# A graph network's one-hot build: which operand of the comparison comes from PSUM, and which from SBUF

## The chip, the cores and the metric

The kernel is one program on one core of a Trainium2 chip. The metric is the device time of that program in microseconds (us). The kernel before takes 4377.04 us, the median of three runs (4375.05 to 4377.4).

## The reference

What is computed is a message-passing layer with batch norm, a residual and a layer norm, and then a weighted graph convolution with the same again. There are 12,500 nodes of 256 features and 212,500 edges, sorted by destination.

```python
def _L0_gnn_ref(h, edge_index, edge_attr, W1, b1, W2, b2, gamma, beta, eps_gin):
    agg = jax.ops.segment_sum(h[src], dst, num_segments=N)
    z = (1.0 + eps_gin) * h + agg
    z = jax.nn.relu(z @ W1 + b1) @ W2 + b2
    z = (z - mean(z, 0)) * jax.lax.rsqrt(var(z, 0) + BN_EPS) * gamma + beta
    return z + h

def _L1_gnn_ref(x, edge_row, edge_col, edge_val, weight):
    gathered = edge_val[:, None] * x[edge_col]
    support = jax.ops.segment_sum(gathered, edge_row, num_segments=N_NODES)
    return jax.nn.relu(support @ weight)

x = _layernorm(x + _L0_gnn_ref(x, [src, dst], ...))
x = _layernorm(x + _L1_gnn_ref(x, src, dst, edge_weight, weight))
```

## The kernel before

The 12,500 nodes are 98 tiles of 128. The 212,500 edges are 831 pairs of chunks; a chunk is 128 edges, one on each partition. The program has two long stages. The first (up to about 2116 us of the trace) computes the segment sum and the two dense products of the first layer, and beside them sorts the edges for the second layer. The second (from about 2320 us) is the weighted sum over the sorted edges.

**The first stage, engine by engine.**

- POOL (GpSimd) fetches the rows of `x` that the edges name, with one indirect DMA for each chunk (`gather`, L552), so two for a pair and 1664 in all. They go into a ring of 32 pairs. Each reads 128 row numbers, one on each partition, from the SBUF tensor `idx`. Before every fourth pair POOL waits (`s_entered`) until PE has used the pair that stood in that place of the ring. After every eighth pair it copies 8 pairs of self weights (L565).
- SP passes landed pairs on eight at a time: it waits for the DMA semaphore of a quarter of the ring and raises `s_landed` by 8 (L458), 104 times in all. PE looks at `s_landed` twice in a tile, ahead of the first four pairs of the tile and ahead of the rest.
- DVE (VectorE) builds for each tile j the one-hot matrices that assign the edges of a chunk to the 128 nodes of the tile (`ones_of_tile`, L899, in the inner function `equal`). Element (edge, n) is 1 where n + 128 j equals the edge's destination. It does so three times for a tile: for the pair shared with the tile before (`shared_of`, 256 elements a partition), for up to eight pairs (`heads_of`, 2048) and for the last pair (`last_of`, 256). The text calls these three the trio of a tile. A loop for tiles with more pairs stands between the first two; no tile of this data enters it.
- PE (TensorE) multiplies these one-hots with the gathered rows into the tile's sum (L1293 for the shared pair, L1283 for the others; four matmul records of the trace are one pair), and runs the dense products of earlier tiles in between.
- Between the trios DVE sorts: one block of 18 pairs for every two tiles, with `members`, `keyed`, `places` and `take`. In the order of a block: members, half of keyed, the trio of tile 2k+1, the other half of keyed, statistics, places, take, the trio of tile 2k+2. Before a trio DVE loads ten registers from a table (L379) and waits until PE has finished the tile before the previous one (`s_acc`).

**The comparison at L899** is one SCALAR_TENSOR_TENSOR, `(in0 + scalar) == in1`. `in0` is `p_iota`, the numbers 0 to 127 as floats, which stand in PSUM and are repeated for every chunk; `scalar` is the tile's first node, one float on each partition (`tile_base`); `in1` is `dstT` in SBUF, one destination for each edge, each held for 128 elements. `p_iota` also serves L881 and L884 of the sort.

`dstT` is written by ScalarE out of PSUM at the start (L1590), and is read besides by L771 and L778 of the sort and by L930, which finds self loops.

Of the kernel before, what the change touches and what calls it, by code (L numbers as in the profile page):

```python
# [6 lines left out]
P = 128  # L7
# [24 lines left out]
BIG = 1 << 20  # L32
# [22 lines left out]
def gnn(nc, x, src, dst, edge_weight, w1, b1, w2, b2, gamma, beta, eps_gin, w3, lists, stage_dram, z_dram, x1_dram, out):  # L55
# [29 lines left out]
    with ctx:  # L85
        def sb(name, shape, dt):
            return ctx.enter_context(nc.sbuf_tensor(name, shape, dt))
# [42 lines left out]
        parts_i = sb("parts_i", [P, 2, COLS], i32)  # L130
        current = sb("current", [P, 2, COLS], f32)
        tile_base = sb("tile_base", [P, NT], f32)
        self_next = sb("self_next", [P, RING, 2], f32)
        ranks_f = sb("ranks_f", [P, THIRDS + 1, NB1], f32)
        slot_is = sb("slot_is", [P, 2, WIDTH, SLOTS], f32)
# [502 lines left out]
        def _(dve):  # L638
# [22 lines left out]
            setup(nc.vector.tensor_copy(sweep_f[:, :], sweep_i[:, :]))  # L661
            sync()
            setup(nc.vector.tensor_scalar(ident[:, :], iota_f[:, 0:P], part_f[:, 0:1], None, ALU.is_equal))
            setup(nc.vector.tensor_scalar(after_bf[:, :], iota_f[:, 0:P], part_f[:, 0:1], None, ALU.is_gt))
            setup(nc.vector.tensor_scalar(run_offset[:, :], part_f[:, :], float(SLOTS), None, ALU.mult))
            setup(nc.vector.memset(ones_bf[:, :], 1.0))
# [96 lines left out]
            def members(k):  # L763

                some = ds(k * SUPER, SUPER)
                src_k = srcT[:, some, :].rearrange("p r c -> p (r c)")
                dst_k = dstT[:, some, :].rearrange("p r c -> p (r c)")
                self_k = selfT[:, some, :].rearrange("p r c -> p (r c)")
                nc.vector.tensor_scalar(bucket_i[:, :], src_k, 8, None, ALU.arith_shift_right).then_inc(s_sort, 1)
                nc.vector.tensor_scalar(local_i[:, :], src_k, BUCKET - 1, None, ALU.bitwise_and).then_inc(s_sort, 1)  # L770
                nc.vector.tensor_scalar(pad[:, :], dst_k, float(BIG), None, ALU.is_ge).then_inc(s_sort, 1)  # L771
                after(k, 3)
                nc.vector.scalar_tensor_tensor(out=pad[:, :], in0=self_k, scalar=0.0, in1=pad[:, :],
                                               op0=ALU.not_equal, op1=ALU.max).then_inc(s_sort, 1)
                after(k, 4)
                nc.vector.scalar_tensor_tensor(out=bucket_f[:, :], in0=pad[:, :], scalar=64.0, in1=bucket_i[:, :], op0=ALU.mult, op1=ALU.add).then_inc(s_sort, 1)
                nc.vector.scalar_tensor_tensor(out=p_bucket, in0=pad[:, :], scalar=64.0, in1=bucket_i[:, :], op0=ALU.mult, op1=ALU.add).then_inc(s_sort, 1)
                nc.vector.scalar_tensor_tensor(out=key[:, :], in0=dst_k, scalar=float(BUCKET),  # L778
                                               in1=local_i[:, :], op0=ALU.mult, op1=ALU.add).then_inc(s_sort, 1)
                after(k, 7)  # L780
                nc.vector.tensor_tensor(p_same, p_bucket.rearrange("p (q a) -> p q a", q=THIRDS).unsqueeze(3).to_broadcast([P, THIRDS, SPAN, SPAN]),
                                        bucket_f[:, :].rearrange("p (q b) -> p q b", q=THIRDS).unsqueeze(2).to_broadcast([P, THIRDS, SPAN, SPAN]),
                                        ALU.is_equal).then_inc(s_sort, 1)
                nc.vector.tensor_tensor(member, p_bucket.unsqueeze(2).to_broadcast([P, COLS, NBK]),  # L784
                                        iota_f[:, 0:NBK].unsqueeze(1).to_broadcast([P, COLS, NBK]), ALU.is_equal).then_inc(s_sort, 1)
                after(k, 9)
                nc.vector.tensor_tensor(p_same, p_same, before_mask[:, :, :].unsqueeze(1).to_broadcast([P, THIRDS, SPAN, SPAN]),
                                        ALU.mult).then_inc(s_sort, 1)
                of_thirds = member.rearrange("p (q c) j -> p q c j", q=THIRDS)
                quarter = SPAN // 4  # L790
                with nc.allow_low_precision(reason="counts up to 12 are whole in bfloat16"):
                    nc.vector.tensor_tensor(half_sum, of_thirds[:, :, 0:2 * quarter, :], of_thirds[:, :, 2 * quarter:SPAN, :],
                                            ALU.add).then_inc(s_sort, 1)
                    after(k, 11)
                    nc.vector.tensor_tensor(half_sum[:, :, 0:quarter, :], half_sum[:, :, 0:quarter, :], half_sum[:, :, quarter:2 * quarter, :],
                                            ALU.add).then_inc(s_sort, 1)
                    after(k, 12)
                    nc.vector.tensor_tensor(row_total[:, :, 0:NBK], half_sum[:, :, 0, :], half_sum[:, :, 1, :], ALU.add).then_inc(s_sort, 1)
                    after(k, 13)
                    nc.vector.tensor_tensor(row_total[:, :, 0:NBK], row_total[:, :, 0:NBK], half_sum[:, :, 2, :], ALU.add).then_inc(s_member, 1)  # L800
                dve.wait_ge(s_member, k + 1)
                stand(dve)
# [88 lines left out]
            def ones_of_tile(j, bank):  # L891

                new, head, m4, m2, _, _, _, shared, off, sweep = entry(dve, j)
                counted = sweep * RING + off
                base = tile_base[:, j:j + 1] if isinstance(j, int) else tile_base[:, ds(j, 1)]

                def equal(to, at, n):
                    at = nc.s_assert_within(at, 0, ROWS - n, skip_runtime_bounds_check_because=IN_RANGE)
                    return nc.vector.scalar_tensor_tensor(  # L899
                        out=to.rearrange("p b c n -> p (b c) n"),  # L900
                        in0=p_iota.unsqueeze(1).to_broadcast([P, 2 * n, P]), scalar=base,
                        in1=dstT[:, ds(at, n), :].rearrange("p b c -> p (b c)").unsqueeze(2).to_broadcast([P, 2 * n, P]),
                        op0=ALU.add, op1=ALU.is_equal)

                if not (isinstance(j, int) and j < 2):
                    dve.wait_ge(s_acc, j - 1)
                    stand(dve)
                equal(shared_of[bank], shared, 1).then_inc(s_onehot, 1)
                with dve.If(new < m4):
                    with dve.Fori(new, m4, 2 * TWO) as p:  # L910
                        for b in range(0, 2 * TWO, TWO):
                            dve.wait_ge(s_added, p + counted + (TILE_ONES + b - TWO))
                            stand(dve)
                            equal(loop_of[:, b:b + TWO], p + b, TWO).then_inc(s_onehot, TWO)
                with dve.If(m4 < head):
                    dve.wait_ge(s_added, m4 + counted + (TILE_ONES - TWO))
                    stand(dve)
                    equal(loop_of[:, 0:TWO], m4, TWO).then_inc(s_onehot, TWO)
                equal(heads_of[bank], head, BATCH)
                equal(last_of[bank], m2, 1).then_inc(s_onehot, TILE_ONES - 1)  # L920
# [6 lines left out]
                                       z_pair[:, ds(m & 1, 1), f, :].rearrange("p a n -> p (a n)")).then_inc(s_zst, 1)  # L927

            dve.wait_ge(s_lists, TURNS)
            setup(nc.vector.tensor_tensor(selfT[:, :, :], srcT[:, 0:ROWS, :], dstT[:, :, :], ALU.subtract))  # L930
            sync()
            setup(nc.vector.scalar_tensor_tensor(out=selfT[:, :, :], in0=selfT[:, :, :], scalar=0.0, in1=wT[:, :, :],
                                                 op0=ALU.is_equal, op1=ALU.mult))
# [297 lines left out]
        def _(pe):  # L1231
# [19 lines left out]
                        n_bank += 1  # L1251

            pe.wait_ge(s_const, 4)
            pe.wait_ge(s_setup, 9 + 2 * NB)
            for b in range(NB):
                nc.tensor.matmul(p_counts, ones[:, :], below[:, b, :, :].rearrange("p a t -> p (a t)"), start=(b == 0), stop=(b == NB - 1))
            pe.wait_ge(s_setup, 9 + 2 * NB + 2)
            nc.tensor.matmul(p_unsorted, all_ones[:, :], unsorted_p[:, :], start=True, stop=True).then_inc(s_counted, 1)

            pe.wait_ge(s_table, 1)  # L1260
# [309 lines left out]
        def _(act):  # L1570
# [14 lines left out]
            for to in (srcT, dstT, wT):  # L1585
                for c in range(2):
                    for b0 in range(0, NB, 4):
                        n = min(4, NB - b0)
                        act.wait_ge(s_turned, n_bank + 1)
                        nc.scalar.activation(to[:, b0 * P:(b0 + n) * P, c], ps[:, banks[n_bank % 4], 0:n * P], ACT.Copy).then_inc(s_lists, 1)  # L1590
                        n_bank += 1
                if to is srcT:

                    act.wait_ge(s_lists, n_bank)
                    for c in range(2):
                        nc.scalar.activation(to[:, PADP:PADP + RING, c], to[:, 0:RING, c], ACT.Copy).then_inc(s_wrap, 1)
# [283 lines left out]
```

## Time and profile before

| | |
|---|---|
| median of 3 runs | 4377.04 us (4375.05 to 4377.4) |
| the profiled execution, its own time | 4377.4 us |
| its span, first to last instruction | 4374.5 us |
| busy: PE, PE weight load | 3432.7 us, 2823.7 us |
| busy: POOL | 3195.1 us |
| busy: DVE | 2605.9 us |
| busy: ACT | 411.9 us |
| gathers of the first stage (L552) | 1664, busy 1586.4 us, 953 ns each |
| one-hots of the first stage (L899) | 294, busy 316.1 us, 1103 ns each over two sizes |

A row of a group gives the line, the engine, the operation, out<-in, the shape and the count; then the busy time in us and the mean of one in ns; then the idle time of the engine just before them and what ended it. "Issue" is idle time that nothing in the profile accounts for. The trace names a wait by what released it last.

### The profile page before, as it was taken

To read this page: it belongs to the slowest core of one execution; us is meant where nothing else is said; L and a number is where in the kernel's file an instruction comes from. 1 tells how busy PE (TensorE), PEld (TensorE's weight loads), DVE (VectorE), ACT (ScalarE), POOL (GpSimd) and SP (SyncE) were. 2 spreads that over 40 slices of the span, in tenths; PEclk is the share of its full clock that TensorE was granted. 3 is DMA by queue.
4 is the path that set the end of the run, shared out by engine and by line. 5 is a ranking of instruction groups with operands and counts; after the bars stand their busy time and mean duration, and the time that the engine had idled before them with its cause. 6 is when DMAs were issued, how large, how long until landed. Compare 5 with 4: busy or idle time off the path is not lost.

```text
span 4374.5 us, 69588 instructions
## 1 busy us (share of the span) xinstructions
PE 3432.7 (78%) x16131; PEld 2823.7 (65%) x16132; DVE 2605.9 (60%) x5746; ACT 411.9 (9%) x1055; POOL 3195.1 (73%) x3456
## 2 busy tenths in 40 slices
PE   2788787877778787877636888888888888888887
PEld 2666676766666676766435666676666666666666
DVE  3888787877878787877474344344344344343343
ACT  0000000000000000000151000000000000000001
POOL 6777777777777777777345777777777777777775
PEclk7888888888888898889758999999999999999998
DMA  5344444444444444444583344434434344434343
GB/s 146 112 123 116 121 118 118 118 119 120 116 121 116 121 115 121 118 119 119 161 292 111 113 115 120 119 115 120 120 115 120 117 118 119 120 114 120 114 120 99
DMA packets 305380, 540.19 MB, mean 123 GB/s; under 512 B 85290, under 2 KB 197790, under 8 KB 305326
## 3 DMA queue, kind: packets, MB, share of 16 engines
q0 software_dynamic: 159424, 434.52, 34.5%
q10 hardware_dynamic: 89348, 67.77, 5.0%
q1 hardware_dynamic: 56554, 37.24, 2.9%
q8 instruction: 26, 0.43, 0.0%
q14 instruction: 28, 0.23, 0.0%
HBM read 489.80 MB, written 46.88 MB: 123 GB/s over the span
## 4 chain that ended last, share of the span: by engine, by line
POOL 34%; issue 27%; DVE 24%; DVEq 6%; PE 3%; DMA 2%; ACT 1%; POOLq 1%; ACTq 1%; SPq 0%; PEldq 0%
POOL ring L618 32%; DVE work L887 5%; DVEq L379 5%; DVE slot_is L881 3%; DVE work L784 2%; DVE ps L809 2%; DVE place_f L813 2%; POOL ring L552 1%; PE ps L1493 1%; DVE ones_sb L899 1%; DVE work L884 1%; DMA x_dram<-ring 1%; PE ps L1283 1%; DMA ring<-x_dram,idx 1%; DVE zstats L926 1%
## 5 line engine op out<-in xcount | busy, mean ns | idle before, releaser
L552 POOL DMA_INDIRECT ring<-in_x,idx x1664 | 1586.4, 953 | 503.7 <-issue 473.3
L618 POOL DMA_INDIRECT ring<-x_dram,idx x1612 | 1524.1, 945 | 521.0 <-issue 489.5
L1493 PE MATMUL ps<-ring,work 128*128 x6448 | 1527.1, 392 | 334.3 <-SPq L528 332.1
L1493 PEld LDWEIGHTS ps<-ring,work 128*128 128x128 f32 x6448 | 1221.7, 194 | 625.0 <-issue 465.6
L1154 DVE TENSOR_SCALAR work<-ps,dstT,wT 128x256 f32<-128x256 f32 x1612 | 741.8, 534 | 1136.0 <-PE ps L1493 1065.7
L1283 PE MATMUL ps<-ring,ones_sb 128*128 x3324 | 899.2, 418 | 133.4 <-DVE ones_sb L899 71.4
L1283 PEld LDWEIGHTS ps<-ring,ones_sb 128*128 128x128 f32 x3324 | 676.2, 210 | 286.1 <-issue 186.3
L899 DVE SCALAR_TENSOR_TENSOR ones_sb<-ps,tile_base,dstT 128x256 f32<-128x256 f32 (+1 forms) x294 | 316.1, 1103 | 219.2 <-issue 205.7
L1366 PEld LDWEIGHTS ps<-work 128*128 128x128 f32 x3384 | 414.6, 191 | 14.6 <-DVE work L887 2.3
L1366 PE MATMUL ps<-work 128*128 128x128 f32 x3384 | 415.8, 274 | 1.4 <-DVE work L887 1.4
L1293 PE MATMUL ps<-ring,ones_sb 128*128 x384 | 152.7, 536 | 233.8 <-DVE ones_sb L899 217.5
L884 DVE TENSOR_TENSOR work<-ps,current 128x768 f32<-128x768 f32 x282 | 266.6, 946 | 0.0
L887 DVE TENSOR_TENSOR work<-slot_is,ps 128x768 f32<-128x768 f32 x282 | 265.6, 942 | 0.0
L1293 PEld LDWEIGHTS ps<-ring,ones_sb 128*128 128x128 f32 x384 | 88.0, 254 | 264.1 <-issue 252.5
L1623 ACT ACTIVATE z_pair<-ps,cols 128x256 f32 (+1 forms) x98 | 41.2, 471 | 1496.6 <-DVE zstats L926 1451.9
L1784 ACT ACTIVATE work<-ps 128x512 f32<-128x512 f32 x49 | 29.3, 597 | 1446.9 <-PE ps L1523 1446.9
L881 DVE TENSOR_TENSOR slot_is<-ps,current 128x384 f32<-128x384 f32 x282 | 154.8, 549 | 6.7
L590 POOL DMA_INDIRECT lists<-work,target x47 | 45.5, 967 | 113.2 <-DMA lists<-work,target 71.9
L809 DVE TENSOR_TENSOR ps<-ps,work 128x588 f32<-128x588 f32 x141 | 109.7, 778 | 21.4 <-DVE place_f L813 0.5
L813 DVE TENSOR_REDUCE place_f<-ps 128x12 f32<-128x588 f32 x141 | 108.7, 771 | 20.6
L1346 PE MATMUL ps<-hidT,w2s 128*128 128x256 f32 x392 | 115.5, 424 | 3.8 <-ACT hidT L1613 3.8
L1450 PE MATMUL ps<-ident,ones_sb 128*128 128x128 f32 x196 | 48.0, 426 | 83.8 <-DVE ones_sb L1077 68.9
(244 smaller groups left out, 2160.2 us busy)
## 6 DMA issues: line engine op xcount, KB each, us to landing
ring<-in_x,idx POOLq DMA_INDIRECT x1664
ring<-x_dram,idx POOLq DMA_INDIRECT x1612, 2.7
z_dram<-z_pair ACTq DMA_DIRECT2D x49, 256.0 KB, 3.1
ones_sb<-x_dram ACTq DMA_DIRECT2D x49, 256.0 KB
ring<-z_dram SPq DMA_DIRECT2D x24, 512.0 KB, 6.0
ring<-in_x SPq DMA_DIRECT2D x24, 512.0 KB, 7.0
x_dram<-ring ACTq DMA_DIRECT2D x24, 512.0 KB, 4.3
out<-ones_sb ACTq DMA_DIRECT2D x48, 256.0 KB
```

Of the source, the lines that this page charges most:

```text
L379: _, values = nc.values_load_multi_w_load_instructions(table[0:1, ds(j, 1), :].rearrange("a t f -> a (t f)"), engines=[eng.engine], min_va ...
L552: nc.gpsimd.indirect_dma_start(out=ring[:, q, c, :], out_offset=None, in_=x, in_offset=bass.IndirectOffsetOnAxis(ap=idx[:, q, c:c + 1], ax ...
L618: nc.gpsimd.indirect_dma_start(out=ring[:, q, c, :], out_offset=None, in_=x1_dram, in_offset=bass.IndirectOffsetOnAxis(ap=idx[:, q, c:c + ...
L881: nc.vector.tensor_tensor(slot_is[:, q % 2, :, :], p_iota[:, 0:SLOTS].unsqueeze(1).to_broadcast([P, WIDTH, SLOTS]), current[:, 1, mine].un ...
L884: nc.vector.tensor_tensor(of_run[:, q, :, :], p_iota.unsqueeze(1).to_broadcast([P, WIDTH, P]), current[:, 0, mine].unsqueeze(2).to_broadca ...
L887: nc.vector.tensor_tensor(values[:, q, :, :, :], slot_is[:, q % 2, :, :].unsqueeze(3).to_broadcast([P, WIDTH, SLOTS, 2]), p_packed[:, :, m ...
L899: return nc.vector.scalar_tensor_tensor(out=to.rearrange("p b c n -> p (b c) n"), in0=p_iota.unsqueeze(1).to_broadcast([P, 2 * n, P]), sca ...
L1154: last = nc.vector.tensor_scalar(to[:, b, c, :], bucket_nodes, dstT[:, ds(at + b, 1), c], wT[:, ds(at + b, 1), c], ALU.is_equal, ALU.mult)
L1283: last = nc.tensor.matmul(wide, ones_of[:, b, c, :], summands[:, ds((p + b) & (RING - 1), 1), c, :].rearrange("p a d -> p (a d)"), start=F ...
L1293: nc.tensor.matmul(wide, shared_of[bank][:, 0, c, :], summands[:, ds((new + (RING - 1)) & (RING - 1), 1), c, :].rearrange("p a d -> p (a d)"),
L1366: last = nc.tensor.matmul(p_pack, of_run[:, q, c, :], values[:, q, c, :, :].rearrange("p n f -> p (n f)"), start=(q == 0 and c == 0), stop ...
L1493: last = nc.tensor.matmul(to[:, t * D:(t + 1) * D], ones_of[:, b, c, t * P:(t + 1) * P], ring[:, ds((p + b) & (RING - 1), 1), c, :].rearra ...
```

## The change

The comparison is written with its signs turned and its operands exchanged. Before it was `iota + base == dst`; now it is `-dst + base == -iota`. `dstT` holds the destinations negated, because ScalarE copies them out of PSUM with a scale of -1, and a new SBUF tensor `minus_iota` holds 0 to -127. `in0` is now `dstT` and `in1` is `minus_iota`, both in SBUF; `p_iota` is no longer read at this line. The scalar pointer, the shapes, the types and the count of these instructions stay the same. The readers of `dstT` are adapted (a comparison and two signs). One instruction is new, the one that fills `minus_iota` at the start of the program, and the semaphore counts of two waits of PE go up by one for it. Apart from it every engine issues the same instructions in the same order.

```diff
@@ -130,6 +130,7 @@
+        minus_iota = sb("minus_iota", [P, P], f32)
@@ -661,6 +662,7 @@
             setup(nc.vector.tensor_scalar(ident[:, :], iota_f[:, 0:P], part_f[:, 0:1], None, ALU.is_equal))
+            setup(nc.vector.tensor_scalar(minus_iota[:, :], iota_f[:, 0:P], -1.0, None, ALU.mult))
@@ -768,14 +770,14 @@
-                nc.vector.tensor_scalar(pad[:, :], dst_k, float(BIG), None, ALU.is_ge).then_inc(s_sort, 1)
+                nc.vector.tensor_scalar(pad[:, :], dst_k, -float(BIG), None, ALU.is_le).then_inc(s_sort, 1)
...
-                nc.vector.scalar_tensor_tensor(out=key[:, :], in0=dst_k, scalar=float(BUCKET),
+                nc.vector.scalar_tensor_tensor(out=key[:, :], in0=dst_k, scalar=-float(BUCKET),
@@ -898,9 +900,8 @@
                     return nc.vector.scalar_tensor_tensor(
                         out=to.rearrange("p b c n -> p (b c) n"),
-                        in0=p_iota.unsqueeze(1).to_broadcast([P, 2 * n, P]), scalar=base,
-                        in1=dstT[:, ds(at, n), :].rearrange("p b c -> p (b c)").unsqueeze(2).to_broadcast([P, 2 * n, P]),
-                        op0=ALU.add, op1=ALU.is_equal)
+                        in0=dstT[:, ds(at, n), :].rearrange("p b c -> p (b c)").unsqueeze(2).to_broadcast([P, 2 * n, P]),
+                        scalar=base, in1=minus_iota[:, :].unsqueeze(1).to_broadcast([P, 2 * n, P]), op0=ALU.add, op1=ALU.is_equal)
@@ -927,7 +928,7 @@
-            setup(nc.vector.tensor_tensor(selfT[:, :, :], srcT[:, 0:ROWS, :], dstT[:, :, :], ALU.subtract))
+            setup(nc.vector.tensor_tensor(selfT[:, :, :], srcT[:, 0:ROWS, :], dstT[:, :, :], ALU.add))
@@ -1251,10 +1252,10 @@
-            pe.wait_ge(s_setup, 9 + 2 * NB)
+            pe.wait_ge(s_setup, 10 + 2 * NB)
@@ -1587,7 +1588,8 @@
-                        nc.scalar.activation(to[:, b0 * P:(b0 + n) * P, c], ps[:, banks[n_bank % 4], 0:n * P], ACT.Copy).then_inc(s_lists, 1)
+                        nc.scalar.activation(to[:, b0 * P:(b0 + n) * P, c], ps[:, banks[n_bank % 4], 0:n * P], ACT.Copy,
+                                             scale=-1.0 if to is dstT else 1.0).then_inc(s_lists, 1)
```

## Rows read from the trace of the kernel before

**Rows 1.** Who waited for whom, 100 to 2100 us: total, times, longest.
```profile
POOL ring L552 <- issue: 450.1, 1479, 0.3
PE ps L1293 <- DVE ones_sb L899: 217.5, 52, 6.0
DVE ones_sb L899 <- issue: 199.6, 94, 3.6
...
PE ps L1283 <- DVE ones_sb L899: 71.4, 63, 2.1
...
POOL ring L552 <- PE ps L1283: 12.1, 13, 8.4
...
PE ps L1283 <- SPq L458: 2.7, 3, 1.1
```

**Rows 2.** Groups of instructions, POOL, 100 to 2100 us.
```profile
L552 POOL DMA_INDIRECT ring<-in_x,idx x1587 | 1508.4, 950 | 476.4 <-issue 450.1 <-PE ps L1283 12.1
L565 POOL COPY ring<-self_next 128x16 f32<-128x16 f32 x99 | 22.3, 225 | 0.4
```

**Rows 3.** Groups of instructions on DVE, shapes apart, whole span.
```profile
L899 DVE SCALAR_TENSOR_TENSOR ones_sb<-ps,tile_base,dstT 128x2048 f32<-128x2048 f32 x98 | 230.4, 2351 | 4.9
...
L899 DVE SCALAR_TENSOR_TENSOR ones_sb<-ps,tile_base,dstT 128x256 f32<-128x256 f32 x196 | 93.9, 479 | 214.3 <-issue 205.7 <-PE ps L1266 8.5
...
L844 DVE SCALAR_TENSOR_TENSOR taken<-run_at,part_f,many 128x50 f32<-128x50 f32 x47 | 12.5, 266 | 0.0
```

**Rows 4.** Timeline, 1009 to 1012.4 us: start, us, engine, line.
```profile
1009.17 3.27 DVE L899 SCALAR_TENSOR_TENSOR ones_sb<-ps,tile_base,dstT 128x256 f32<-128x256 f32 x3 [3.39 <-issue]
1009.79 0.94 POOL L552 DMA_INDIRECT ring<-in_x,idx  x1 [0.31 <-issue]
...
1011.03 0.95 POOL L552 DMA_INDIRECT ring<-in_x,idx  x1 [0.30 <-issue]
```

**Rows 5.** Timeline, 42.7 to 49 us, at the start of the program.
```profile
42.72 0.95 POOL L552 DMA_INDIRECT ring<-in_x,idx  x1 [0.30 <-issue]
...
43.47 2.02 DVE L930 TENSOR_TENSOR selfT<-srcT,dstT 128x1792 f32<-128x1792 int32 x1
43.97 2.33 POOL L552 DMA_INDIRECT ring<-in_x,idx  x1 [0.30 <-issue]
45.52 2.02 DVE L932 SCALAR_TENSOR_TENSOR selfT<-selfT,wT 128x1792 f32<-128x1792 f32 x1
46.61 1.75 POOL L552 DMA_INDIRECT ring<-in_x,idx  x1 [0.30 <-issue]
...
47.81 0.29 DVE L937 COPY ps<-iota_f 128x128 f32<-128x128 f32 x1
48.67 0.95 POOL L552 DMA_INDIRECT ring<-in_x,idx  x1 [0.30 <-issue]
```

**Rows 6.** Timeline, 1016.9 to 1018.5 us, in the middle of the stage.
```profile
1017.01 0.61 DVE L792 TENSOR_TENSOR work<-work 128x882 bf16<-128x882 bf16 x1
...
1017.30 1.13 POOL L552 DMA_INDIRECT ring<-in_x,idx  x1 [0.30 <-issue]
```

**Rows 7.** Timeline, 1086.5 to 1088 us: DVE instructions that overlap.
```profile
1086.59 0.27 DVE L844 SCALAR_TENSOR_TENSOR taken<-run_at,part_f,many 128x50 f32<-128x50 f32 x1
...
1086.70 0.98 POOL L552 DMA_INDIRECT ring<-in_x,idx  x1 [0.30 <-issue]
...
1086.79 0.19 DVE L847 SCALAR_TENSOR_TENSOR within<-pad,within 128x36 f32<-128x36 f32 x1
```

**Rows 8.** One line, SP's L458, 2070 to 2121 us: count, min/median/max ns, first and last.
```profile
L458 SPq EVENT_SEMAPHORE  x3: 17/17/17, 2078.2 to 2120.0; - x3
```

**Rows 9.** L1283 alone in one stretch: length, PE busy and count.
```profile
0.00:2113.20 2113.20, 884.38 (x3264) 664.14 (x3264) 0.86 0.42 120
```

**Rows 10.** Timeline of PE, tile 95 and the start of tile 96.
```profile
2099.24 0.28 PE L1278 MATMUL ps<-zeros 1*128 1x257 bf16 x1
2099.73 1.13 PE L1293 MATMUL ps<-ring,ones_sb 128*128 x4 [0.21 <-issue]
2101.50 2.00 PE L1283 MATMUL ps<-ring,ones_sb 128*128 x8 [0.64 <-issue]
...
2137.96 0.37 PE L1278 MATMUL ps<-zeros 1*128 1x257 bf16 x1 [21.53 <-ACT agg L1604]
```

**Rows 11.** Groups of instructions on ACT, shapes apart, 0 to 60 us.
```profile
L1590 ACT ACTIVATE dstT<-ps 128x512 f32<-128x512 f32 x2 | 1.3, 632 | 3.1 <-PE ps L1248 3.1
```

More of the change, by code:

```diff
@@ L1253, in _ @@
             pe.wait_ge(s_const, 4)
-            pe.wait_ge(s_setup, 9 + 2 * NB)
+            pe.wait_ge(s_setup, 10 + 2 * NB)
             for b in range(NB):
                 nc.tensor.matmul(p_counts, ones[:, :], below[:, b, :, :].rearrange("p a t -> p (a t)"), start=(b == 0), stop=(b == NB - 1))
-            pe.wait_ge(s_setup, 9 + 2 * NB + 2)
+            pe.wait_ge(s_setup, 10 + 2 * NB + 2)
             nc.tensor.matmul(p_unsorted, all_ones[:, :], unsorted_p[:, :], start=True, stop=True).then_inc(s_counted, 1)
```

## The prediction

> **What bounds the kernel now.** I first read the waits of the first stage, since the changed instruction runs nowhere else. The reader is to see there that PE waits for the one-hots of L899, 217.5 us at the shared pair and 71.4 us at the others, and hardly ever for landed rows (2.7 us by SP's L458) [rows 1]. So the stage goes at DVE's pace. The groups of POOL come next. A gather is busy 0.95 us, and the next starts 0.30 us later, idle "by issue" each time: 1587 gathers and 99 copies fill 1530.7 us, the idle time is 476.4 us, and 12.1 us of that is a wait for space in the ring [rows 2]. Together they are the whole 2000 us. POOL therefore has a fixed pace of 1.25 us a gather and no spare time at all. It isn't the bound only because its pace is a hair faster than DVE's, so that it stays ahead.
>
> How far ahead is the number that decides how much delay POOL can take unseen. I take it at the end of the stage, ahead of tile 95. By 2113.20 us PE has made 3264 matmuls of L1283, at four a pair 816 pairs [rows 9]. The first group of that tile starts at 2101.50 us and needs the quarter that ends with pair 816 [rows 10]. SP passed the last three quarters on from 2078.2 to 2120.0 us; they end with pairs 816, 824 and 832, so the one needed came at 2078.2 us [rows 8]. The lead is 23.3 us. After tile 95 PE waits 21.5 us for other work before tile 96 [rows 10], so the last two quarters have far more time.
>
> **What a DVE instruction with two SBUF inputs does to a gather.** Now the one-hots read `in0` from PSUM, and gathers beside them are undisturbed: inside the trio of 3.27 us two gathers take 0.94 and 0.95 us [rows 4]. The three places where a gather begins under an instruction of DVE with both inputs in SBUF look otherwise [rows 5, 6]:
> - L930 runs 43.47 to 45.49; the gather begun at 43.97 ends at 46.30, 0.81 after it, and took 2.33 us.
> - L932 runs 45.52 to 47.54; the gather begun at 46.61 ends at 48.36, 0.82 after it, and took 1.75 us.
> - L792 runs 1017.01 to 1017.62; the gather begun at 1017.30 ends at 1018.43, 0.81 after it, and took 1.13 us.
>
> So such a gather is held until the instruction ends at E, and ends at E + 0.82. Begun at t, it costs E - t - 0.13 us more than 0.95. DVE itself isn't slowed: 2.02 us for 1792 elements is the full rate of 1.04 ns, with 0.16 us fixed [rows 5].
>
> The Trainium skill, in "SBUF — State Buffer", section "Who interferes with whom", says that an instruction with two SBUF inputs gets in the way only of a GpSimd instruction that reads SBUF, and infers that making DMA descriptors needs the write side alone, so that a tensor_tensor would not stall such a DMA. By that this change would cost nothing. The three held gathers speak against it.
>
> **The change part by part.** *The instruction itself.* Before, it is 479 ns for 256 elements and 2351 for 2048, so 1.045 ns an element and 0.21 us fixed [rows 3]. With both inputs in SBUF, L932 has 0.16 fixed, and L844, which like L899 has a pointer scalar, 266 - 52 = 214 ns [rows 3, 5]. Pointer and all, that is what L899 has from PSUM. I take no difference. The low bound is 0.06 us less each, 294 x 0.06 = 18 us of DVE.
>
> The Trainium skill, in "Vector Engine (DVE) Microarchitecture Reference", section "Points that are easy to get wrong", says that a scalar_tensor_tensor with two SBUF sources that aren't bf16 runs at half throughput. L932 is one, and runs at full rate. The result of that rule is a rival below.
>
> *The gathers held.* Within a trio the shared one-hot runs 0 to 0.48 us, the heads 0.52 to 2.87 and the last 2.79 to 3.27 (sum of 0.48, 2.35 and 0.48 in 3.27 us, with a register load and branches between the first two, and the last begun before the heads end). The gathers come every 1.25 us, and I let their phase be even:
> - Begun from -0.03 to 0.35 (30%): held by the shared one, 0.19 on average; the next begins at 0.48 + 0.82 + 0.30 = 1.60 and is held by the heads, 2.87 - 1.60 - 0.13 = 1.14. Together 1.33.
> - Begun 0.35 to 0.49 (11%): free; the next, at about 1.67, is held 1.07.
> - Begun 0.49 to 1.22 (59%): held by the heads, 2.74 - 0.86 = 1.88.
>
> The mean is 0.40 + 0.12 + 1.11 = 1.6 us a tile; the bounds by phase are 1.0 and 2.25. This supposes that a held gather gets in when the heads end, though the last one-hot has already begun. L844 and L847 are such a pair: L847 begins at 1086.79 while L844 runs until 1086.86, and the gather begun at 1086.70 under L844 takes 0.98 us, so it ends 0.82 after L844 and isn't held for L847, which ends at 1086.98 [rows 7]. If it doesn't get in there, 0.4 us a tile come on top.
>
> *The sum.* POOL is late by 95 x 1.6 = 152 us when it has fetched pair 816 for tile 95. The lead of 23 us hides the first part. What is left is +129 us. Behind it nothing gives time back: tile 97's one-hots, DVE's work on the targets, tile 96, the batch norm and the second stage all begin from there, and the second stage has no L899. DVE will have idle time in the first stage, but POOL has none to catch up with.
>
> *The rest.* The new instruction is like L937, 0.29 us, once, ahead of the first tile [rows 5]. ScalarE's copy into `dstT` has an immediate scale of -1 in place of 1: four of 0.63 us or less, four times nothing, or at worst as much again, 2.5 us, before POOL is bound by anything [rows 11]. The changed comparison and signs are the same instructions. I add 0.3 us.
>
> The profiled execution took 4377.4 us (span 4374.5 and 2.9 around it), 0.4 above the median. 4377.4 + 129 + 0.3 gives 4507 us.
>
> **The rivals.**
> - *The last one-hot also holds the gather.* POOL is held from the heads to 3.27 us: 2.0 us a tile, 95 x 2.0 - 23 = +167, 4544 us. The heads and the last overlap by 0.08 us without a wait between, as L844 and L847 do; but behind L844 its accumulator is read out, which may be what lets POOL in. At the worst phase 2.65 a tile, 4606 us.
> - *The phases favour the kernel.* Once POOL is the bound, PE starts on a landed quarter, and a trio may always fall at the same point between two gathers. At 1.0 to 1.3 a tile it is +72 to +100, 4449 to 4477 us.
> - *Half rate for L899.* The trio's 2560 elements cost 2.67 us more. The heads would run 0.79 to about 5.28 us and hold a gather about 3.9 us: 95 x 3.9 - 23 = +348, 4725 us.
> - *No conflict,* because L899 holds each of its elements for 128 steps or because only large unbroken reads conflict. Nothing but L899 differs from L932 in this, and no row shows it. Then DVE keeps its pace and the time is 4377 us.
> - *Faster.* The place is the fixed part of L899 on DVE, which bounds the stage. If operands in SBUF shorten it from 0.21 to 0.16 us, PE gets each trio 0.18 us earlier, 98 x 0.18 = 18 us, 4359 us. POOL can't go faster, but its lead of 23 us would just pay for the 18, so this decides only while gathers are held less than 5 / 95 = 0.05 us a tile. L844's 0.21 speaks against it, and so do the rows of held gathers.
>
> **How the numbers follow.** The forecast has 0.50, the last one-hot that holds too 0.24, favourable phases 0.16, half rate 0.04, no conflict 0.04, faster 0.02. The first four are all slower: 0.94. From no change a measurement of this kernel can tell about 0.2%, 9 us. The likeliest is 4507 us, with a range of its own of 4475 to 4540. The range of 8 in 10 takes in most of the two neighbours: 4450 to 4595.
>
> **What would show it.** In the profile after, L552 should still count 1664, with a mean of 953 + 155,000/1664, about 1046 ns, a longest of about 3.2 us in the middle of the stage, and about one or two gathers a tile over 1.1 us. Their ends should lie 0.82 us behind the end of an L899 (its new line). L899 should keep 479 and 2351 ns. PE's waits should pass from the one-hots to landed rows, that is to SP. The 97th L1278 should start near 2267 us instead of 2138, and all behind it should keep its length. If the longest gather is still near 1.3 us in the middle, the conflict isn't there; if held gathers end 0.82 us behind the last one-hot and not the heads, the first rival holds; and if L552 grows by 155 us but the stage by less than 100, the lead was misread.

## The result: 2.4% slower, and where the profile shows it

The changed kernel takes 4480.37 us (median of 4 runs, 4476.32 to 4485.44), the kernel before 4376.79 us. The ratio is 1.0238, with a 95% interval of 1.022 to 1.0255. It is slower, by 104 us; the forecast was 4507 us, within 4450 to 4595. Of the executions reported below, one of the last version took 7581.92 us where its other three took 4355.34 to 4356.75, and the ratio given there leaves it out.

The page of the changed kernel, POOL's gathers, PE's use of them and the one-hots (L553, L1284 and L901 are L552, L1283 and L899 of before):

```profile
L553 POOL DMA_INDIRECT ring<-in_x,idx x1664 | 1708.6, 1027 | 502.8 <-issue 473.1
...
L1284 PE MATMUL ps<-ring,ones_sb 128*128 x3324 | 935.8, 431 | 390.2 <-SPq L459 348.5
...
L901 DVE SCALAR_TENSOR_TENSOR ones_sb<-dstT,tile_base,minus_iota 128x256 f32<-128x256 f32 (+1 forms) x294 | 318.5, 1110 | 226.5 <-issue 187.3
```

The same 1664 gathers are busy 1708.6 us instead of 1586.4, 122 us more, and their idle time is what it was. The 294 one-hots, which are all that was changed, are busy 2.4 us more. The chain of that page has POOL's L553 with 30% of the span, where the page before had L552 with 1%.

The waits from 100 to 2200 us, to be held against [rows 1] (total, times, longest):

```profile
POOL ring L553 <- issue: 445.4, 1464, 0.3
PE ps L1284 <- SPq L459: 301.3, 62, 14.3
...
PE ps L1294 <- DVE ones_sb L901: 27.4, 8, 5.6
...
PE ps L1284 <- DVE ones_sb L901: 19.2, 11, 5.9
```

These are of the stretch 100 to 2200 us, 100 us longer than [rows 1]. PE waited 289 us for one-hots and 3 us for landed rows. Now it is 47 us and 301 us. The bound has passed from DVE to POOL.

The trios of tiles 43, 44 and 45 on the timeline (start, us, engine, line), which answer to [rows 4]:

```profile
1004.04 3.28 DVE L901 SCALAR_TENSOR_TENSOR ones_sb<-dstT,tile_base,minus_iota 128x256 f32<-128x256 f32 x3 [1.03 <-issue]
...
1004.15 1.20 POOL L553 DMA_INDIRECT ring<-in_x,idx  x1 [0.30 <-issue]
...
1005.65 2.10 POOL L553 DMA_INDIRECT ring<-in_x,idx  x1 [0.30 <-issue]
...
1030.05 3.32 DVE L901 SCALAR_TENSOR_TENSOR ones_sb<-dstT,tile_base,minus_iota 128x256 f32<-128x256 f32 x3 [2.82 <-issue]
...
1030.65 0.94 POOL L553 DMA_INDIRECT ring<-in_x,idx  x1 [0.30 <-issue]
...
1031.89 1.89 POOL L553 DMA_INDIRECT ring<-in_x,idx  x1 [0.30 <-issue]
...
1034.09 0.95 POOL L553 DMA_INDIRECT ring<-in_x,idx  x1 [0.30 <-issue]
...
1047.88 3.29 DVE L901 SCALAR_TENSOR_TENSOR ones_sb<-dstT,tile_base,minus_iota 128x256 f32<-128x256 f32 x3 [1.04 <-issue]
...
1047.97 0.95 POOL L553 DMA_INDIRECT ring<-in_x,idx  x1 [0.30 <-issue]
1049.22 2.37 POOL L553 DMA_INDIRECT ring<-in_x,idx  x1 [0.30 <-issue]
...
1051.90 0.95 POOL L553 DMA_INDIRECT ring<-in_x,idx  x1 [0.30 <-issue]
```

In the trios of tiles 44 and 45 one gather is held under the heads and takes 1.89 or 2.37 us. The second of these ends at 1051.59. Its trio began at 1047.88 and its heads end about 2.89 us later, at 1050.77, so the gather ends 0.82 us behind the heads, while the last one-hot runs on to 1051.17. The gather before it, begun 0.60 us into the trio in one and 0.09 in the other, gets through. Tile 43 shows the commoner case of an odd tile: the gather begun about 0.1 us in is held by the shared one-hot (1.20 us), and the next by the heads (2.10 us). Together that is 1.40 us above 0.95 each, against 1.42 in tile 45 and 0.93 in tile 44.

The end of the stage: the last three quarters that SP passes on, and PE at tile 96.

```profile
L459 SPq EVENT_SEMAPHORE  x3: 17/17/17, 2197.7 to 2242.5; - x3
```

```profile
2198.36 3.79 PE L1284 MATMUL ps<-ring,ones_sb 128*128 x8 [3.34 <-SPq L459]
...
2237.68 0.37 PE L1279 MATMUL ps<-zeros 1*128 1x257 bf16 x1 [21.86 <-ACT agg L1606]
```

Pair 816 comes at 2197.7 us instead of 2078.2 [rows 8], 119.5 us later, and PE, which had it 23.3 us ahead of its need, now waits for it. Tile 96 begins at 2237.68 instead of 2137.96 [rows 10], 99.7 us later. Behind it nothing has changed: the profiled run took 4476.3 us against 4377.4, 98.9 more. So of 119.5 us the lead of 23.3 hid 20.

### The profile page after: what moved, and what is told of

The parts are those of the page before. It is cut to its first block, busy times and chain, and to the rows that moved or that the text cites. A ratio compares the mean times of both kernels' runs of the same rounds, so it can differ in the third digit from the quotient of the medians.

```text
span 4473.0 us, 69589 instructions
## 1 busy us (share of the span) xinstructions
PE 3437.8 (77%) x16131; PEld 2829.6 (63%) x16132; DVE 2623.7 (59%) x5747; ACT 414.0 (9%) x1055; POOL 3318.0 (74%) x3456
## 4 chain that ended last, share of the span: by engine, by line
POOL 62%; issue 22%; PE 5%; DVE 5%; DMA 3%; POOLq 1%; DVEq 1%; ACT 1%; ACTq 0%; SPq 0%; PEldq 0%
POOL ring L619 31%; POOL ring L553 30%; PE ps L1284 2%; PE ps L1494 1%; DMA x_dram<-ring 1%; DMA ring<-x_dram,idx 1%; DVE work L889 1%; POOLq L630 1%; PE ps L1367 1%; DVEq L380 1%; DMA z_dram<-z_pair 1%; DVE work L886 0%; ACT ring L1725 0%; DMA ring<-in_x,idx 0%; POOL ring L566 0%
## 5 line engine op out<-in xcount | busy, mean ns | idle before, releaser
L553 POOL DMA_INDIRECT ring<-in_x,idx x1664 | 1708.6, 1027 | 502.8 <-issue 473.1
L1284 PE MATMUL ps<-ring,ones_sb 128*128 x3324 | 935.8, 431 | 390.2 <-SPq L459 348.5
L1284 PEld LDWEIGHTS ps<-ring,ones_sb 128*128 128x128 f32 x3324 | 694.7, 216 | 549.2 <-issue 443.4
L901 DVE SCALAR_TENSOR_TENSOR ones_sb<-dstT,tile_base,minus_iota 128x256 f32<-128x256 f32 (+1 forms) x294 | 318.5, 1110 | 226.5 <-issue 187.3
L1367 PEld LDWEIGHTS ps<-work 128*128 128x128 f32 x3384 | 429.8, 197 | 17.9 <-DVE work L889 2.9
L1367 PE MATMUL ps<-work 128*128 128x128 f32 x3384 | 428.3, 279 | 2.1 <-DVE work L889 2.1
L815 DVE TENSOR_REDUCE place_f<-ps 128x12 f32<-128x588 f32 x141 | 108.7, 771 | 20.6
L1347 PE MATMUL ps<-hidT,w2s 128*128 128x256 f32 x392 | 106.3, 397 | 3.6 <-ACT hidT L1615 3.6
```

Source lines behind the costliest of these rows:

```text
L553: nc.gpsimd.indirect_dma_start(out=ring[:, q, c, :], out_offset=None, in_=x, in_offset=bass.IndirectOffsetOnAxis(ap=idx[:, q, c:c + 1], ax ...
L901: return nc.vector.scalar_tensor_tensor(out=to.rearrange("p b c n -> p (b c) n"), in0=dstT[:, ds(at, n), :].rearrange("p b c -> p (b c)"). ...
L1284: last = nc.tensor.matmul(wide, ones_of[:, b, c, :], summands[:, ds((p + b) & (RING - 1), 1), c, :].rearrange("p a d -> p (a d)"), start=F ...
L1367: last = nc.tensor.matmul(p_pack, of_run[:, q, c, :], values[:, q, c, :, :].rearrange("p n f -> p (n f)"), start=(q == 0 and c == 0), stop ...
```

## The experiments

**Theory A**, the prediction's: a gather is held where, and only where, a DVE instruction reads both inputs from SBUF, until that instruction ends, and POOL, which has no idle time of its own, becomes the bound. The rivals are that the order of the operands costs (B), or that DVE pays. The first four runs test this.

**Operands exchanged, iota left in PSUM.**

```diff
-                        in0=p_iota.unsqueeze(1).to_broadcast([P, 2 * n, P]), scalar=base,
-                        in1=dstT[:, ds(at, n), :].rearrange("p b c -> p (b c)").unsqueeze(2).to_broadcast([P, 2 * n, P]),
-                        op0=ALU.add, op1=ALU.is_equal)
+                        in0=dstT[:, ds(at, n), :].rearrange("p b c -> p (b c)").unsqueeze(2).to_broadcast([P, 2 * n, P]), scalar=base,
+                        in1=p_iota.unsqueeze(1).to_broadcast([P, 2 * n, P]),
+                        op0=ALU.subtract, op1=ALU.is_equal)
```

> The kernel before with the operands exchanged but the iota left in PSUM: (dst - base) == iota, in0 = dstT in SBUF, in1 = p_iota in PSUM. Theory A (a gather is held only where both inputs of a DVE instruction are in SBUF, and POOL then bounds the first stage): no gather is held by a one-hot, L552 keeps a mean of 953 ns, time 4377 us within 5. Theory B (the order of the operands, with the held destination as the first stream, is what costs): about 4480 us.

Measured: 4377.08 us, ratio 0.9999 (0.9989 to 1.0008). In its trace L552 has 953 ns again. B falls: the order is free, and either of the two inputs in PSUM is enough.

**Only the iota moved to SBUF.**

```diff
-                        in0=p_iota.unsqueeze(1).to_broadcast([P, 2 * n, P]), scalar=base,
+                        in0=iota_f[:, 0:P].unsqueeze(1).to_broadcast([P, 2 * n, P]), scalar=base,
```

> The kernel before with nothing changed but the place of the iota: in0 = iota_f in SBUF instead of p_iota in PSUM, same order, same signs. Theory A: gathers are held as in the changed kernel, 1.2 to 1.5 us a tile, L552 has a mean near 1027 ns, time 4480 us within 10. Theory B (order of operands, negated destinations): 4377 us.

Measured: 4482.43 us, ratio 1.0241 (1.0224 to 1.0258). One word's change in the kernel before gives the whole loss, and signs, order and the negated copies have no part in it:

```profile
L552 POOL DMA_INDIRECT ring<-in_x,idx x1664 | 1711.9, 1029 | 504.1 <-issue 472.7 <-PE ps L1283 13.2 <-DMA idx<-in_src 4.3
```

**Only the short one-hots from SBUF** (`in0=(iota_f[:, 0:P] if n == 1 else p_iota)...`).

> Only the two one-hots of 256 elements of each tile read the iota from SBUF; the heads (2048 elements) read it from PSUM as before. Theory A, held until the instruction ends and no longer: a hold is at most 0.25 us, 3 to 11 us of POOL over the stage, which the lead of about 20 us hides: 4377 us within 5. Rival (each contact with a two-input instruction costs POOL something fixed, whatever its length; two of three such instructions are here): 60 us or more, 4440 us.

Measured: 4378.67 us, ratio 1.0002 (0.9992 to 1.0011). The groups of this run show which forms read what, and what POOL paid:

```profile
L552 POOL DMA_INDIRECT ring<-in_x,idx x1664 | 1589.4, 955 | 503.0 <-issue 473.4 <-PE ps L1283 11.5 <-DMA idx<-in_src 4.0
```

```profile
L899 DVE SCALAR_TENSOR_TENSOR ones_sb<-ps,tile_base,dstT 128x2048 f32<-128x2048 f32 x98 | 230.4, 2351 | 4.7
...
L899 DVE SCALAR_TENSOR_TENSOR ones_sb<-iota_f,tile_base,dstT 128x256 f32<-128x256 f32 x196 | 94.6, 483 | 213.8 <-issue 205.0 <-PE ps L1266 8.8
```

196 two-input instructions cost POOL 3.0 us, the 98 long ones the rest of 122. The cost goes by length, not by number. The 3 us don't show in the time.

**The heads in four instructions.**

```diff
-                equal(heads_of[bank], head, BATCH)
+                for b in range(0, BATCH, TWO):
+                    equal(heads_of[bank][:, b:b + TWO], head + b, TWO)
```

> The changed kernel with the heads built by four instructions of 512 elements instead of one of 2048, all from SBUF. Theory A (a gather gets in as soon as one instruction ends, though the next has begun): holds of at most 0.5 us, together about 0.3 us a tile, nearly within the lead; DVE pays 0.25 to 0.45 us a tile for three more instructions, so the stage goes by DVE again: 4400 to 4420 us. Rival (a row of such instructions without a wait between holds the gather until the last one ends): holds as long as before or longer, 4500 us or more.

Measured: 4422.21 us, ratio 1.0101 (1.0084 to 1.0118), 2 us over the range expected. The same elements from SBUF hold POOL for 40 us in place of 122:

```profile
L553 POOL DMA_INDIRECT ring<-in_x,idx x1664 | 1626.5, 977 | 503.4 <-issue 471.6 <-PE ps L1285 13.3 <-DMA idx<-in_src 4.1
```

The trio of tile 44 in this run, now of six one-hots, with three of the gathers beside it:

```profile
1029.46 3.65 DVE L901 SCALAR_TENSOR_TENSOR ones_sb<-dstT,tile_base,minus_iota 128x256 f32<-128x256 f32 x6 [3.20 <-issue]
1029.68 1.09 POOL L553 DMA_INDIRECT ring<-in_x,idx  x1 [0.30 <-issue]
...
1031.07 1.15 POOL L553 DMA_INDIRECT ring<-in_x,idx  x1 [0.30 <-issue]
1032.53 1.02 POOL L553 DMA_INDIRECT ring<-in_x,idx  x1 [0.30 <-issue]
```

And its waits, 100 to 2100 us:

```profile
PE ps L1295 <- DVE ones_sb L901: 219.6, 46, 5.8
...
PE ps L1285 <- DVE ones_sb L901: 98.8, 70, 2.5
```

The four stand in a row with no wait between them, and a gather gets in at the end of one of them: the one begun at 1031.07 ends at 1032.22, 0.82 us behind the second of the four (1031.40), while the third and the fourth run on to 1032.72. The rival with one long hold falls. PE waits for one-hots again, so most of the 45 us lost here are DVE's, for its three further instructions: 747 ns each for 512 elements against 2366 for 2048. A trio takes 3.65 to 3.68 us instead of 3.27 to 3.28, about 0.4 more, 37 us over 95 tiles. Where the other 8 us go isn't shown; PE's waits for SP are 8.0 us here against 2.7. Cutting the heads up thus ends most of the hold but doesn't win the time back.

**Is it POOL's lateness itself that costs?** Four unused copies on POOL after every eighth pair of the kernel before, nothing on DVE.

```diff
+                            for _ in range(4):
+                                nc.gpsimd.tensor_copy(spare_self[:, (q // QUARTER) * 4 + _, :, :], self_next[:, q + 1 - QUARTER:q + 1, :])
                             selves_of(q + 1 - QUARTER, self_next)
```

> The kernel before with four more POOL copies of 8 pairs of self weights after every eighth pair (output unused), and nothing of DVE changed. POOL is made late without any hold: 100 x 4 x 0.23 to 0.35 us, 92 to 140 us. Theory A: what is over the lead of about 20 us goes straight into the time, +70 to +120 us, and the time grows by the delay of POOL's gather for pair 816 minus 20 us. Rival (the changed kernel's time comes from DVE or PE, not from POOL): 4377 us.

Measured: 4406.73 us, ratio 1.0065 (1.0049 to 1.0082). The size was missed. The copies are busy 61 us together, not 92 to 140, as copies in a row overlap:

```profile
L587 POOL COPY spare_self<-self_next 128x16 f32<-128x16 f32 x400 | 61.2, 198 | 0.3
```

```profile
L459 SPq EVENT_SEMAPHORE  x3: 17/17/17, 2132.2 to 2175.5; - x3
```

The rule held: pair 816 is passed on 54.0 us later than before (2132.2 against 2078.2), the profiled run takes 34.7 us more (4412.1 against 4377.4), so the lead hid 19 us. The medians differ by 29.6 us, as the profiled run was the longest of the four. PE waits 209.3 us for SP in 100 to 2100 us. POOL's lateness without any conflict has the same kind of effect.

**Theory C, phase.** The hold is 1.25 us a tile (122.2 / 98) where an even phase should give 1.6. On the timeline above the gather that gets through begins 0.60 us into the trio of an even tile. That isn't chance: it is 0.57 to 0.62 again in 28 of the 49 even tiles, and 0.07 to 0.13 in 32 of the 49 odd ones. The reading is this: a held gather ends 0.82 us behind the heads, and so POOL's gathers take their timing from DVE; the next trio follows 17.8 or 24.8 us later as long as DVE does not wait, so it meets the gathers at the same point each time. To move that point I put a pause on DVE, one instruction that reads PSUM and whose output is unused, ahead of the trio of every tile 2k+1.

```diff
+                nc.vector.tensor_tensor(pause[:, :, :], p_iota.unsqueeze(1).to_broadcast([P, 6, P]),
+                                        iota_f[:, 0:P].unsqueeze(1).to_broadcast([P, 6, P]), ALU.mult)
                 ones_of_tile(2 * k + 1, 1)
```

> The changed kernel with one more DVE instruction of 384 elements (one input in PSUM, about 0.47 us from start to start, its output unused) ahead of the trio of every tile 2k+1. Theory C (a held gather sets POOL's phase to DVE's, so that the next trio meets the gathers always at the same point): the later trio holds its gather longer, mean hold 1.27 to about 1.48 us a tile, 95 x 0.21 = +20 us, 4500 us. Rival D (phases even, POOL the bound): 4480 us. Rival E (DVE still sets the pace): 49 x 0.47 = +23 us, 4503 us; the next run tells C from E.

> As the run before, with 768 elements, about 0.87 us from start to start. Theory C: the trio of tile 2k+1 now comes so late that the next gather has slipped in ahead of it; mean hold about 1.1 us a tile, 95 x -0.17 = -16 us, 4464 us, that is faster than with the shorter pause and faster than with none. Rival D: 4480 us. Rival E: 49 x 0.87 = +43 us, 4523 us.

> The kernel before with the same pause of 768 elements. If DVE sets the pace of the first stage in the kernel before, as read from its waits: 49 x 0.87 = +43 us, 4420 us. If POOL already did: 4377 us.

Measured: 4484.15 us (3 x 128 elements, 4480.14 to 4495.84), 4487.7 us (6 x 128, 4471.3 to 4491.68) and, in the kernel before, 4376.12 us, ratio 0.9999 (0.999 to 1.0009). C had 4500 and 4464 for the first two, and neither came. By the terms set for the third, 4377 us would have meant that POOL already sets the pace of the kernel before; its trace gives another reason. None of the three did what was meant. Two stretches of DVE, in the kernel before and in that kernel with the pause:

```profile
1024.81 0.94 DVE L887 TENSOR_TENSOR work<-slot_is,ps 128x768 f32<-128x768 f32 x1
1026.77 3.28 DVE L899 SCALAR_TENSOR_TENSOR ones_sb<-ps,tile_base,dstT 128x256 f32<-128x256 f32 x3 [1.02 <-issue]
```

```profile
1023.70 0.94 DVE L888 TENSOR_TENSOR work<-slot_is,ps 128x768 f32<-128x768 f32 x1
1024.56 0.95 DVE L1025 TENSOR_TENSOR pause<-ps,iota_f 128x768 f32<-128x768 f32 x1
1025.66 3.28 DVE L900 SCALAR_TENSOR_TENSOR ones_sb<-ps,tile_base,dstT 128x256 f32<-128x256 f32 x3
```

From the instruction ahead to the trio it is 1.96 us in both. DVE's datapath idles there for 1.02 us while its sequencer loads and computes the ten registers, and 0.95 us of work went into that gap for nothing. So these three runs don't test the phase. They suggest that at this trio the kernel before isn't bound by DVE's busy time but by DVE's sequencer with its register loads. Whether DVE bounds it at all is left to the last run below.

With longer pauses (9, 12 and 14 times 128 elements, the last by a reduction):

> The changed kernel with a pause of 1152 elements on DVE ahead of the trio of every tile 2k+1. The pauses of 384 and 768 elements fell wholly into the 1.0 us in which DVE waits there for its own registers and did not move the trio; of this one about 0.4 us is left over, so the trio comes 0.4 us later. Theory C (a held gather sets POOL's phase to DVE's): the gather that was held near the trio's start is now missed and the next is held by the heads for longer, mean hold about 1.46 us a tile instead of 1.27, +18 us, 4498 us. Rival D (phases even): 4480 us. Rival E (DVE sets the pace): 49 x 0.4 = +20 us, 4500 us.

> As the run before with 1536 elements: the trio of tile 2k+1 comes about 0.8 us later than in the changed kernel. Theory C: now one more gather fits in ahead of it and gets through, mean hold about 1.05 us a tile, 95 x -0.22 = -21 us, 4459 us: more work on DVE and less time. Rival D: 4480 us. Rival E: 49 x 0.8 = +39 us, 4519 us.

> The changed kernel with a still longer pause ahead of the trio of every tile 2k+1, 1792 elements read from PSUM by a reduction. The pauses of 1152 and 1536 elements moved that trio by 0.17 and 0.6 us (18.0 and 18.4 us behind the one before, against 17.8), and the gather that it met was held 1.42 and 1.81 us. By the same step this one moves it by 0.85 us. Theory C: the gather then begins about 0.53 us into the trio, before the heads close the way, gets through, and the next is held only 0.95 to 1.1 us; mean hold about 1.1 us a tile, 95 x -0.17 = -16 us against the changed kernel, 4464 us, and some 40 us under the run with the shorter pause. Rival E (DVE's own length sets the pace): 49 x 0.85 = +42 us, 4522 us, 12 us over it.

Measured: 4484.04, 4502.74 and 4508.46 us, ratios 1.0242 (1.0225 to 1.0259), 1.0282 (1.0265 to 1.0299) and 1.0298 (1.0284 to 1.0312). C had 4498, 4459 and 4464 for them, E had 4500, 4519 and 4522, and D, which has even phases, 4480 for the first two. C missed all three, and only D's 4480 for the first came near. The groups of POOL in the three:

```profile
L554 POOL DMA_INDIRECT ring<-in_x,idx x1664 | 1713.5, 1030 | 503.0 <-issue 473.3 <-PE ps L1287 12.0 <-DMA idx<-in_src 4.0
```

```profile
L554 POOL DMA_INDIRECT ring<-in_x,idx x1664 | 1732.8, 1041 | 503.3 <-issue 474.4 <-PE ps L1287 10.2 <-DMA idx<-in_src 4.0
```

```profile
L554 POOL DMA_INDIRECT ring<-in_x,idx x1664 | 1737.2, 1044 | 502.7 <-issue 472.5 <-PE ps L1286 12.2 <-DMA idx<-in_src 3.9
```

Against the changed kernel POOL is busy 4.9, 24.2 and 28.6 us more, and the median times are 3.7, 22.4 and 28.1 us more (3.9, 28.0 and 27.6 between the profiled runs). Trio and held gather of a typical odd tile in the second and in the third:

```profile
881.81 3.13 DVE L902 SCALAR_TENSOR_TENSOR ones_sb<-dstT,tile_base,minus_iota 128x256 f32<-128x256 f32 x3
882.62 2.75 POOL L554 DMA_INDIRECT ring<-in_x,idx  x1 [0.30 <-issue]
```

```profile
925.01 3.13 DVE L902 SCALAR_TENSOR_TENSOR ones_sb<-dstT,tile_base,minus_iota 128x256 f32<-128x256 f32 x3
...
925.54 3.04 POOL L554 DMA_INDIRECT ring<-in_x,idx  x1 [0.30 <-issue]
```

The held gather begins 0.81 and 0.53 us into the trio (1.34 in the changed kernel's tile 45, 1.61 in its tile 43). A later trio meets it earlier and holds it longer, 1.8 and 2.1 us, as C says in kind. What C said would come next, that a gather at 0.53 gets through as the one at 0.60 does in the even tiles, did not: expected 4464, measured 4508. The reason is in the row above it. The trio takes 3.13 us here and not 3.29, for the pause gives the sequencer time to work ahead, and the heads now begin 0.39 us into the trio instead of 0.54. The gather came 0.14 us behind the heads' start, and was held; at 0.60 in the even tiles, with heads that begin at 0.52, it is 0.08 behind, and passes. So the pauses show that the hold goes by the point at which trio and gather meet; that time follows the hold is what the figures of POOL suggest. They don't show that a longer pause can make the kernel faster; that wasn't reached. By time alone DVE's own length isn't excluded as the cause (49 x 0.6 = 29 us for the second), but it predicts 42 us for the third, where 28 came. That 1.25 us is where the phase settles by itself is thus read from the traces; no run set the phase and got a forecast time.

**A version that beats both.** If the kernel before is bound by DVE's sequencer, and POOL is 20 us ahead, then the register loads can be put where the sequencer has time, and no more than those 20 us can come out.

```diff
-            def members(k):
+            def members(k, loads):
...
+                loaded = [entry(dve, j) for j in loads]
...
-                new, head, m4, m2, _, _, _, shared, off, sweep = entry(dve, j)
+                new, head, m4, m2, _, _, _, shared, off, sweep = loaded or entry(dve, j)
...
-                members(k)
+                loaded = members(k, (2 * k + 1, 2 * k + 2))
...
-                ones_of_tile(2 * k + 1, 1)
+                ones_of_tile(2 * k + 1, 1, loaded[0])
...
-                ones_of_tile(2 * k + 2, 0)
+                ones_of_tile(2 * k + 2, 0, loaded[1])
```

The loads stand behind the 1764-element instruction of `members`.

> The kernel before with the ten registers of both trios of a block loaded early, behind the instruction of 1764 elements of the sort (2 us, during which the sequencer only waits). All arithmetic stays. If DVE's chain with its sequencer sets the pace of the kernel before and POOL is only about 20 us ahead: DVE saves 1 to 4 us a block of 42.9, but POOL can't follow, so no more than its lead comes out: 4377 - 20 = 4357 us, and PE then waits for landed rows (SP) instead of one-hots. If POOL already set the pace: 4377 us.

Measured: 4356.42 us, ratio 0.9948 (0.9928 to 0.9968) against the kernel before. The waits, 100 to 2100 us:

```profile
PE ps L1285 <- SPq L458: 204.1, 49, 13.4
...
PE ps L1295 <- DVE ones_sb L901: 14.8, 10, 3.0
PE ps L1285 <- DVE ones_sb L901: 14.2, 9, 2.1
```

PE waits for landed rows now, with POOL undisturbed (L552 954 ns): SP passes pair 816 on at 2079.0 us, as before (2078.2), and tile 96 begins 20 us earlier, at 2117.95. So 21 us came out, the lead, and POOL is the bound at 1.25 us a gather. The granted clock of the first 2100 us was 0.89 against 0.86 before, but a faster PE doesn't bring rows sooner. DVE's idle time ahead of the shared and last one-hots fell from 214.3 us to 44.9, and ahead of the instruction that follows the loads (L787 of before) it rose from 6.9 to 127.2:

```profile
L901 DVE SCALAR_TENSOR_TENSOR ones_sb<-ps,tile_base,dstT 128x256 f32<-128x256 f32 x196 | 93.4, 476 | 44.9 <-PE ps L1268 22.5 <-DVE ps L873 18.4 <-issue 3.7
...
L788 DVE TENSOR_TENSOR ps<-ps,before_mask 128x432 f32<-128x432 f32 x47 | 29.0, 616 | 127.2 <-issue 127.2
```

So the 2 us instruction hides part of the loads, not all of them.

## Why the prediction was right, point by point, and what it sized wrong

- **DVE sets the pace, POOL has no spare time.** Confirmed for POOL by the slowed POOL (+35 us in the profiled run without a DVE conflict), and for DVE by the early registers (-21 us). The prediction gave DVE's pace to its work as a whole; the pause that cost nothing shows that at the trio of an odd tile it is the sequencer's.
- **A gather under a two-input instruction is held to its end.** Confirmed by one input moved to SBUF (+105 us) and one of two kept in PSUM (0). It ends 0.82 us behind the heads, and the overlapping last one-hot doesn't hold it. The prediction called its three rows the only such places in the kernel before; its trace has more, and they bear it out: under L792 alone 11 gathers took over 0.99 us, and each ended 0.81 or 0.82 us behind it. The rival of the last one-hot falls, by the timeline and by the heads in four.
- **The Trainium skill, "SBUF — State Buffer", section "Who interferes with whom"**: its rule that two SBUF inputs get in the way of a GpSimd instruction that reads SBUF agrees with the gathers, which read their row numbers there. Its inference that a tensor_tensor leaves descriptor generation alone does not agree here: under L930, a tensor_tensor, a gather took 2.33 us, and the scalar_tensor_tensors of L901 held the gathers for 122 us.
- **The instruction keeps its duration.** Nearly: 479 and 2351 ns became 483 and 2366. The 15 ns are heads that wait a little for a gather that got in first; the trio is 3.32 us in tile 44 and 3.29 in tile 45. "DVE itself isn't slowed" was wrong by these 2.4 us in all. Half rate falls.
- **1.6 us a tile** was the term that was mis-sized: it is 122.2 / 98 = 1.25 us, 33 us less over 95 tiles. Two of its steps failed. The phase of the gathers isn't even but is set by the hold itself, and settles where less is lost. And the way isn't closed as soon as an L901 starts: in the changed kernel gathers begun up to 0.096 us behind its start still get in, and from 0.099 us on they are held, so the free stretch between the first two is 0.35 to about 0.62 us and not 0.35 to 0.49. With that alone the prediction's even phases would give about 1.5 us, an estimate by its own working; the other 0.25 us are the phase. The rival of favourable phases named the first of these, at 1.0 to 1.3 us a tile and 4449 to 4477 us; the hold lies in it, and the time 3 us above it. That an early gather gets in could have been read from the kernel before, where L795, 0.40 us long as a rule, waits for one that begins 0.03 us behind its start and takes its usual time (under the same line one begun 0.06 us behind was held, so the moment isn't the same for every instruction):

```profile
502.84 0.46 DVE L795 TENSOR_TENSOR work<-work 128x441 bf16<-128x441 bf16 x1
502.87 0.94 POOL L552 DMA_INDIRECT ring<-in_x,idx  x1 [0.30 <-issue]
```

- **The lead of 23.3 us** hid about 20: 119.5 - 98.9 = 21 in the changed kernel, 54.0 - 34.7 = 19 in the slowed POOL, 125.8 - 105.2 = 21 with the iota in SBUF (pair 816 at 2204.0 us, 4482.6 us profiled). The missing 3.5 us (23.3 against 119.5 - 99.7 = 19.8 up to tile 96) are of two kinds. PE, which now waits for the quarter, starts 0.66 us behind SP. And from there to tile 96 it takes 39.3 us instead of 36.5, of which 1.8 lie in the first eight matmuls, 3.79 us instead of 2.00: in the wait of 3.34 us the granted clock falls to 0.50 (1.2 GHz) and stays there until 2203.5 us, where in the kernel before it is 1.00 (2.4 GHz) from 2087.6 to 2121.8 us. The prediction had no term for either.
- **The sum**: 95 x 1.25 = 119, less 20, is 99, against 98.9 in the profiled runs and 104 between the medians. The sign, the place and the kind of wait were forecast; the 27 us by which 4507 was too high are the 33 of the hold, less 2 of the lead (20.6 hidden, not 23), less 4 by which the median of the changed kernel lies above its profiled run.
- Of the signs named ahead: L553's mean 1027 ns (1046 forecast), its longest gather 3.05 us (3.2), tile 96 at 2238 us (2267), waits passed from one-hots to SP (yes), the second stage unchanged (yes).

## What to carry to other kernels

Where POOL issues indirect DMAs without a pause and something waits for them, keep one input of every long two-input DVE instruction in PSUM, or, where DVE has time to spare, cut the instruction into short ones: it is the length of each instruction that holds the gather, not its number, though here the cut itself cost DVE about 0.4 us a tile. Read how far ahead the engine off the bound is before you price a delay on it, since the first 20 us here cost nothing and the rest cost in full. And look for the idle "by issue" ahead of an instruction: if work put there is free, the sequencer may be the bound, and it is worth moving its register loads.

## What the runs showed that I had not expected

- A hold synchronizes two engines. The gather met the trio of most even tiles 0.6 us in, and the loss settled at 1.25 us a tile instead of 1.6.
- The way closes sharply: of the gathers of the changed kernel one begun 0.096 us after the start of a one-hot got in, and one begun 0.099 us after it was held. For one that gets in DVE waits, as the heads of tile 44 did (2397 ns instead of 2351).
- 0.95 us of DVE work ahead of the trio, 47 times, cost nothing (4376.12 us), and moving register loads alone gave 0.5%.
- In PE's wait of 3.34 us for rows ahead of tile 95 the granted clock fell to 0.50 and stayed there for 5 us after PE had gone on, which cost 1.8 us in its first eight matmuls.
- Work put ahead of a trio shortened the trio itself from 3.29 to 3.13 us, because its second instruction's registers were ready sooner (its heads begin at 0.39 us instead of 0.54).
